# A selective scan on one core: a new order of work in a group, and four slots for delta times u times B

**Trace summary.** One profiled execution on the slowest core, in us unless ns is written; L12 is line 12 of the kernel. 1 busy time (PEld: TensorE's weight loads), 2 busy tenths in 40 slices (PEclk: granted clock), 3 DMA queues, 4 the chain that ended last, 5 costly groups with the idle time before them and its releaser, 6 DMA issues.

```text
span 4088.5 us, 45450 instructions
## 1 busy us (share of the span) xinstructions
PE 3345.1 (82%) x13712; PEld 2012.9 (49%) x13712; DVE 3628.7 (89%) x4313; ACT 2462.3 (60%) x3680; POOL 3592.1 (88%) x1756
## 2 busy tenths in 40 slices
PE   6878888878878888788888888888787887887777
PEld 2444454454554545545445454545455455454444
DVE  5989989988989889899899899989998898999896
ACT  4666656656656566566565665666665665655653
POOL 5989899898898888888898988989989889889996
PEclk8888888888989889898888888889898898988888
DMA  5445454554555555545545455555555555555453
GB/s 190 157 160 162 164 170 155 173 168 155 178 163 160 168 161 170 166 156 171 166 162 173 159 162 171 167 164 158 171 165 162 164 166 174 155 169 162 153 167 113
DMA packets 362790, 669.53 MB, mean 164 GB/s; under 512 B 40721, under 2 KB 41105, under 8 KB 361266
## 3 DMA queue, kind: packets, MB, share of 16 engines
q1 hardware_dynamic: 362546, 666.63, 50.4%
HBM read 648.64 MB, written 17.83 MB: 163 GB/s over the span
## 4 chain that ended last, share of the span: by engine, by line
PE 38%; DVE 20%; POOL 19%; issue 15%; DMA 4%; ACT 2%; SPq 0%; DVEq 0%; POOLq 0%; ACTq 0%
PE yt L331 10%; DVE src L732 10%; POOL dbu L652 10%; PE pf L366 8%; PE px L473 7%; PE pb L425 6%; POOL hp L659 5%; POOL ug L683 4%; DVE chd L741 4%; DVE ug L771 2%; DMA b_rep<-bc_dram 2%; DVE hp L732 2%; PE pf L389 2%; PE yt L402 2%; DMA c_rep<-bc_dram 1%
## 5 line engine op out<-in xcount | busy, mean ns | idle before, releaser
L652 POOL TENSOR_TENSOR dbu<-ug,b_rep 128x1024 f32<-128x1024 f32 x1024 | 2407.8, 2363 | 360.3 <-DVE hp L732 215.3
L509 ACT ACTIVATE src<-delta,a_sb 128x512 f32<-128x512 f32 x2048 | 1374.3, 688 | 1232.1 <-DVE chd L741 1092.2
L732 DVE TENSOR_TENSOR_SCAN src<-src,dbu 128x512 f32<-128x512 f32 x1408 | 1648.5, 1213 | 277.1 <-POOL dbu L652 188.9
L331 PEld LDWEIGHTS yt<-ident,chd 128*128 128x128 f32 x5632 | 788.3, 164 | 622.1 <-issue 386.6
L331 PE MATMUL yt<-ident,chd 128*128 128x128 f32 x5632 | 943.9, 315 | 172.9 <-DVE chd L741 172.9
L741 DVE TENSOR_TENSOR chd<-src,c_rep 128x512 f32<-128x512 f32 x1408 | 907.2, 674 | 0.0
L659 POOL TENSOR_TENSOR hp<-hp,c_rep 128x1024 f32<-128x1024 f32 x320 | 755.8, 2362 | 0.0
L732 DVE TENSOR_TENSOR_SCAN hp<-src,dbu 128x512 f32<-128x512 f32 x640 | 745.0, 1204 | 1.7 <-ACT src L509 1.4
L366 PE MATMUL pf<-xnt,w_xt 128*128 128x512 f32 x984 | 542.7, 670 | 46.4 <-issue 28.5
L331 PE MATMUL yt<-ident,hp 128*128 128x128 f32 x2560 | 408.8, 312 | 209.3 <-POOL hp L659 209.0
L331 PEld LDWEIGHTS yt<-ident,hp 128*128 128x128 f32 x2560 | 344.4, 161 | 391.9 <-POOL hp L659 272.0
(11 more groups left out here) (82 smaller groups left out, 2390.2 us busy)
## 6 DMA issues: line engine op xcount, KB each, us to landing
b_rep<-bc_dram SPq DMA_DIRECT2D x1024, 256.0 KB, 3.8
c_rep<-bc_dram SPq DMA_DIRECT2D x1024, 256.0 KB, 3.9
w_xt<-in_w_in SPq DMA_DIRECT2D x128, 256.0 KB, 3.9
w_zt<-in_w_in SPq DMA_DIRECT2D x128, 256.0 KB, 4.8
side<-in_x SPq DMA_DIRECT2D x96, 256.0 KB, 4.6
out<-side SPq DMA_DIRECT2D x64, 256.0 KB, 3.9
yts<-in_x SPq DMA_DIRECT2D x32, 256.0 KB, 4.0
ug<-in_factors SPq DMA_DIRECT2D x4, 1024.0 KB, 10.1
```

The source lines that it names most:

```text
L331: mm = e.matmul(yt[i][:, j, :], data[:, m % 3, i, j * P:(j + 1) * P], ident[:, :], is_transpose=True, start=False, stop=k % NS == NS - 1 a ...
L509: e.activation(src[q % 3][:, :], delta[:, tile % 4, :], ACT.Exp, bias=0.0, scale=a).then_inc(n_decay, 1)
L652: e.tensor_tensor(dbu[:, k % 3, :, :], ug[:, s:s + PAIR, :], b_rep[k % 3][:, None, :].broadcast_to([P, PAIR, TOK]), ALU.mult).then_inc(n_d ...
L732: e.tensor_tensor_scan(to, src[q % 3][:, :], dbu[:, k % 3, i, :], 0.0, ALU.mult, ALU.add).then_inc(n_scan, 1)
```

**Timings so far.**

| | before |
|---|---|
| time, median of 3 runs | 4094.95 us (4082.28 to 4098.1) |
| profiled execution, its own time | 4090.27 us |
| span in the trace | 4088.5 us |
| VectorE (DVE) busy | 3628.7 us, 89% |
| GpSimd (POOL) busy | 3592.1 us, 88% |
| TensorE (PE) busy | 3345.1 us, 82%, granted clock 0.867 |
| ScalarE (ACT) busy | 2462.3 us, 60% |
| chain that ended last | PE 38%, DVE 20%, POOL 19%, issue 15%, DMA 4% |

**Task.**

```python
xn = _layernorm(x)
xz = einsum('bld,ed->bel', xn, W_in);  u, z = split(xz, 2, axis=1)
u = silu(conv1d(u, conv_w, causal) + conv_b)
dt_r, B, C = split(einsum('bdl,ed->ble', u, W_x), [32, 48])
delta = softplus(einsum('blr,dr->bdl', dt_r, W_dt) + dt_bias);  A = -exp(A_log)
# for every token, channel d and state n:
state = state * exp(delta * A) + delta * u * B
y = sum_n state * C
y = (y + D * u) * silu(z)
s = (y @ _H) @ W_out.T
g = silu(einsum('btd,rde->bte', xn, factors) / sqrt(8) + bias)
out = x + s * g
```

**Modification.** The ring of `dbu` grows from three pairs of tiles to four: GpSimd forms the product three steps ahead of its place in the list, where it was two, and the loads of B go out six steps ahead, where it was five. The memory comes from sharing: the tiles `sp` of softplus now lie in `yts`, and the norm's input tiles of j = 2 and 3 and the second half of the x projection lie in `du`, with the waits that this needs. The steps in which GpSimd multiplies by C move by one, the accumulation of VectorE's products moves by a quarter of a step, and most of the fixed times move. The number and size of the operations stay.

```diff
-POOL_C = (1, 4, 7, 10, 13)
+POOL_C = (2, 5, 8, 11, 14)
-WINDOWS = (5.25, 14.25)
-FIRST_WINDOW = 2.25
+WINDOWS = (6.25, 15.25)
+FIRST_WINDOW = 3.25
 def norm_at(b, j):
-    return (-96 if b == 0 else -72 if b == 1 else -89.4) + .65 * j
+    return (-96 if b == 0 else -75 if b == 1 else -88.6) + .65 * j
 def x_at(b, i):
-    return (-6 + (i + 1) // 2) * NS + (1.25 if i % 2 else 9.25 if i == 0 else 8)
+    return (-6 + (i + 1) // 2) * NS + (.65 if i % 2 else 9.75 if i == 0 else 8.6)
 def taps_at(b, i):
-    return (x_at(b, i) // NS) * NS + (5.625 if x_at(b, i) % NS < 4 else 14.5)
+    return (x_at(b, i) // NS) * NS + (6.625 if x_at(b, i) % NS < 4 else 15.6)
 def z_at(b, i):
-    return (i // PAIR - 1) * NS + 2.875 if i % 2 else (i // PAIR - 2) * NS + 9.625
+    return (i // PAIR - 1) * NS + 3.2 if i % 2 else (i // PAIR - 2) * NS + 10.25
 def ffn_at(b, j):
-    return (j - 2) * NS + 11.25
+    return (j - 2) * NS + 12
-XP = -17
+XP = -15.9
 def dt_at(i):
-    return (i // PAIR - 1) * NS + (6.5, 7.25)[i % PAIR]
+    return (i // PAIR - 1) * NS + (7.1, 7.9)[i % PAIR]
 def out_at(j):
-    return PERIOD + j * NS + 4.25
+    return PERIOD + j * NS + 4.6
 def y_back_at(i):
-    return (i // PAIR + 1) * NS + (1.75, 2.6)[i % PAIR]
+    return (i // PAIR + 1) * NS + (2.2, 3)[i % PAIR]
...
-        dbu = sb("dbu", [P, 3, PAIR, TOK])
+        dbu = sb("dbu", [P, 4, PAIR, TOK])
-        sp = [sb(f"sp{i}", [P, TOK]) for i in range(2)]
+        sp = [yts[:, i, :, :].rearrange("p a b -> p (a b)") for i in range(PAIR)]
-        x_in = [side[1][:, :], side[0][:, :], yts[:, 0, :, :].rearrange("p a b -> p (a b)"),
-                yts[:, 1, :, :].rearrange("p a b -> p (a b)")]
+        x_in = [side[0][:, :], side[1][:, :], du[:, 0, :], du[:, 1, :]]
+        half = du[0:NX, 1, :]
...
 # TensorE
-                        if now == slot(x_at(b, i) + .4 * k):
+                        if now == slot(x_at(b, i) + .25 * k):
-                    if now == slot(t * NS + (1.25, 1.3)[p]):
+                    if now == slot(t * NS + (1.6, 1.65)[p]):
-                        if now == slot(out_at(j) + .4 * i):
+                        if now == slot(out_at(j) + .38 * i):
-                if part in (8, 10) and 0 <= step - 1 < STEPS and not pooled(step - 1):
-                    accumulate(step - 1, part // 2 - 4)
+                if part in (12, 14) and 0 <= step - 1 < STEPS and not pooled(step - 1):
+                    accumulate(step - 1, part // 2 - 6)
 # ScalarE
-                    if now == slot(x_at(b, i) + 1.9):
+                    if now == slot(x_at(b, i) + 1.3):
...
                         e.activation(delta[:, i % 4, :], pf[:, :], ACT.Relu, bias=ch[:, 1, i:i + 1], scale=1.0)
-                        e.wait_ge(n_delta.sem, n_delta.upto(b, max(i - 1, 0)))
-                        if i < 2:
-                            e.wait_ge(n_xdbl.sem, n_xdbl.upto(b, 1))
+                        e.wait_ge(n_yturn.sem, max(n_yturn.upto(b, i // PAIR * PAIR - PAIR), 0))
...
+                        if t == 3 and b + 2 < BATCH:
+                            e.wait_ge(n_xturn.sem, n_xturn.upto(b + 2, p + 3))
+                        elif t == 0:
+                            e.wait_ge(n_xdbl.sem, n_xdbl.upto(b, 1))
...
                         e.activation(du[:, p, :], ug[:, ring(b, i), :], ACT.Identity, bias=0.0,
                                      scale=ch[:, 2, i:i + 1]).then_inc(n_du.sem, 1)
-                    if now == slot((t + 1) * NS + (.75, .85)[p]):
+                    if now == slot((t + 1) * NS + (1.1, 1.2)[p]):
...
-                        if t == 2 and b + 2 < BATCH:
-                            e.wait_ge(n_xturn.sem, n_xturn.upto(b + 2, TT))
-                        elif t == 0 and b == 0:
-                            e.wait_ge(n_xturn.sem, n_xturn.upto(1, TT))
+                        e.wait_ge(n_delta.sem, min(n_delta.upto(b, (t + 2) * PAIR), BATCH * DT))
                         e.copy(yts[:, p, :, :], yt[p][:, :, :]).then_inc(n_yts.sem, 1)
 # GpSimd
-                if k >= 3:
-                    e.wait_ge(n_scan, PAIR * (k - 2))
-                e.tensor_tensor(dbu[:, k % 3, :, :], ug[:, s:s + PAIR, :],
+                if k >= 4:
+                    e.wait_ge(n_scan, PAIR * (k - 3))
+                e.tensor_tensor(dbu[:, k % 4, :, :], ug[:, s:s + PAIR, :],
-                    if now == slot(dt_at(i) + 1.9):
+                    if now == slot(dt_at(i) + (1.8, 2.7)[i % PAIR]):
-                    if now == slot(t * NS + (-5.3, -4.6)[p]):
+                    if now == slot(t * NS + (-6.2, -3.3)[p]):
-                    if now == slot(out_at(j) + 4.25):
+                    if now == slot(out_at(j) + 9.7):
-                if part == 0 and 0 <= step + 2 < STEPS:
-                    times_b(step + 2)
+                if part == 0 and 0 <= step + 3 < STEPS:
+                    times_b(step + 3)
 # VectorE
-                    if now == slot(y_back_at(i) + 1):
+                    if now == slot(y_back_at(i) + 1.15):
 # SyncE
-                            e.wait_ge(n_yturn.sem, n_yturn.upto(b - 2, 4))
+                            e.wait_ge(n_dua.sem, n_dua.upto(b - 2, 6))
                         e.dma_start(x_in[j], x[b, j * P:(j + 1) * P, :]).then_inc(n_xin[j].sem, 16)
-                    if now == slot(out_at(j) + 2.75):
+                    if now == slot(out_at(j) + 4.2):
-                    if now == slot(out_at(j) + 5.5):
+                    if now == slot(out_at(j) + 10.6):
-                if part == 4 and 0 <= step + 5 < STEPS:
-                    load_b(step + 5)
+                if part == 4 and 0 <= step + 6 < STEPS:
+                    load_b(step + 6)
```

More of the change, by code:

```diff
@@ L56, in x_at @@
     if b == 1:
-        return (1.25, 7.75, 10, 17.25, 23.75, 26, 33.25, 39.5)[i] - PERIOD
-    return (-6 + (i + 1) // 2) * NS + (1.25 if i % 2 else 9.25 if i == 0 else 8)
+        return (.65, 8.7, 10.5, 16.65, 24.7, 26.5, 32.65, 40)[i] - PERIOD
+    return (-6 + (i + 1) // 2) * NS + (.65 if i % 2 else 9.75 if i == 0 else 8.6)
 def taps_at(b, i):
@@ L64, in taps_at @@
     if b == 1 and i in (1, 4, 7):
-        return x_at(b, i) + 2.25
-    return (x_at(b, i) // NS) * NS + (5.625 if x_at(b, i) % NS < 4 else 14.5)
+        return x_at(b, i) + 1.5
+    return (x_at(b, i) // NS) * NS + (6.625 if x_at(b, i) % NS < 4 else 15.6)
 def x_silu_at(b, i):
@@ L73, in x_silu_at @@
     first = (taps_at(b, i) // NS) * NS
-    return first + WINDOWS[1] if taps_at(b, i) - first < 14 else first + NS + WINDOWS[0]
+    return first + WINDOWS[1] if taps_at(b, i) - first < 15 else first + NS + WINDOWS[0]
 def z_at(b, i):
     if b == 0 and i < 4:
-        return (-5, -3, 2.75, 3)[i]
-    return (i // PAIR - 1) * NS + 2.875 if i % 2 else (i // PAIR - 2) * NS + 9.625
+        return (-5, -3, 3.5, 4)[i]
+    return (i // PAIR - 1) * NS + 3.2 if i % 2 else (i // PAIR - 2) * NS + 10.25
 def z_silu_at(b, i):
@@ L91, in ffn_at @@
     if b == 0:
-        return (11.25, NS + 3.75, NS + 11.25, 2 * NS + 3.75)[j]
-    return (j - 2) * NS + 11.25
+        return (12, NS + 4.5, NS + 12, 2 * NS + 4.5)[j]
+    return (j - 2) * NS + 12
 def ffn_silu_at(b, j):
@@ L287, in program @@
         f_part.append(chd[:, 0:2, :, :].rearrange("p a b c -> p (a b) c"))
-        fold_b = [b_rep[0], b_rep[1], c_rep[0], c_rep[1], c_rep[2], c_rep[3], sp[0], sp[1]]
+        fold_b = [t[:, :] for t in b_rep[:2] + c_rep] + [w_zt[i][:, :, :].rearrange("p a b -> p (a b)") for i in range(2)]
         def ring(b, i):
@@ L560, in front @@
                     e.wait_ge(n_xproj.sem, n_xproj.upto(b, 1))
[L561 to L564, removed]
+                    if b > 0:
+                        e.wait_ge(n_dua.sem, n_dua.upto(b, 0))
+                    e.copy(half, pb[NX:2 * NX, :]).then_inc(n_half.sem, 1)
                 for i in range(DT):
@@ L572, in front @@
                         e.activation(delta[:, i % 4, :], pf[:, :], ACT.Relu, bias=ch[:, 1, i:i + 1], scale=1.0)
-                        e.wait_ge(n_delta.sem, n_delta.upto(b, max(i - 1, 0)))
-                        if i < 2:
-                            e.wait_ge(n_xdbl.sem, n_xdbl.upto(b, 1))
-                        e.activation(t[:, :], pf[:, :], ACT.Abs, bias=ch[:, 1, i:i + 1],
+                        e.wait_ge(n_yturn.sem, max(n_yturn.upto(b, i // PAIR * PAIR - PAIR), 0))
+                        e.activation(t, pf[:, :], ACT.Abs, bias=ch[:, 1, i:i + 1],
                                      scale=1.0).then_inc(n_abs.sem, 1)
@@ L579, in front @@
                         e.wait_ge(n_abs.sem, n_abs.upto(b, i + 1))
-                        e.activation(t[:, :], t[:, :], ACT.Exp, scale=-1.0).then_inc(n_exp.sem, 1)
+                        e.activation(t, t, ACT.Exp, scale=-1.0).then_inc(n_exp.sem, 1)
                     if now == slot(dt_at(i) + 1.4):
                         e.wait_ge(n_exp.sem, n_exp.upto(b, i + 1))
-                        e.activation(t[:, :], t[:, :], ACT.Ln, bias=1.0).then_inc(n_ln.sem, 1)
```

(35 more changed lines are left out.)

**Effect.** Slower: a run takes 1.4% more time than it did.

The changed kernel takes 4149.72 us (4095.55 before), a ratio of 1.0145 with a 95% interval of 1.0131 to 1.016: slower, where the prediction said 4015 us. One of its four executions was slow (4262.45 us at a granted clock of 0.797, the others 4147.8 to 4151.18 us at 0.884 to 0.885); the ratio leaves it out.

A forecast was written before the change was run, and what follows sets the result against it. The prediction took no single engine as the bound: VectorE, GpSimd and TensorE hold each other up through small rings. It summed 4095 - 95 - 10 + 25 = 4015 us, between 3930 and 4110.

The forecast's parts named there:

- the price of the new order: D times u waits for the norm's transposes in 14 batches, about 2 us each, some hidden: gives back 25 us.
- a gain of 10 us: Later accumulation of chd takes waits out of TensorE; counted as 10 us, since the chain is there in only part of a group.
- The fourth slot: GpSimd stands one product (2.36 us) further ahead at a group's end, removing about half of VectorE's dbu wait, 95 us.
- The strongest way to end slower: hp times C behind one more dbu product on GpSimd: TensorE 2.363 us late in 64 groups, 151 us, giving about 4165 us.

**Why the prediction was wrong.**

**The main cause of the slowdown: two loads in SyncE's list stood too close to their use in the new order.** Weights of the x projection: TensorE now comes to that projection 9 us earlier in three groups of four, because the last products by C and the sum of D times u, for which it used to wait, stand behind the projection now; it stood 202.3 us for the weights in all (2.0 before). With the load 1.5 steps earlier in the list the kernel took 4121.9 us instead of 4149.7. Second input tile of the norm: its load had been moved from 5.9 to 3.8 steps ahead, and VectorE, the busiest engine, stood 45.2 us for it (3.1 before). Put back, the kernel took 4116.1 us. Counted alone, the two are 28 + 33 = 61 us, no less than the whole loss of 54 us. Their lead is short because SyncE issues in the order of its list and stands at a load until the tile it overwrites is free: 919 us in all at loads of B, which stood in front of the weights, and 1761 us at loads of C, one of which stood in front of the norm's tile. The Trainium skill, "DMA: Bandwidth & Descriptors", section "Anatomy of one DMA — SWDGE (gpsimd) path", says for DMAs issued by GpSimd that the engines that move the data wait on no semaphore, the issuing sequencer does. For SyncE this trace agrees: one load of C went out at 1769.31 us, GpSimd's product that freed its tile ended at 1769.29, and the norm's tile, some loads further in the list, went out at 1771.29.

**A third, smaller one:** in the first sequence the x projection of one tile was placed 1.8 steps behind the one before, whose taps must first free the same PSUM bank (2.25 before). ScalarE stood up to 8.5 us, VectorE 6 us for decays. Moved apart by 1.05 steps, on top of the norm's load, the kernel took 4099.7 us instead of 4116.1. With all three mended the changed kernel took 4065.1 us, 0.6% below the kernel before it.

**The step that failed is the price of the new order**, which the forecast put at 25 us, for D times u waiting for the norm in the shared tile at about 2 us in each of 14 batches. That wait was 6.4 us in all 14, and another of the same sharing, before the half of the x projection that now lies there too, was 16.3 us; both are waits of ScalarE, and no run shows what they cost the kernel. The three places that the forecast did not price (the weights' load, the norm's load, the x projections of the first sequence) cost 77 us one by one, 85 together. It counted which waits go, and not what an engine that arrives earlier finds. TensorE's wait for VectorE's products by C fell from 172.9 to 14.8 us, forecast as a gain of 10 us, and its wait for the copy of yt before D times u from 151.6 to 24.4; but it waited more for weights and for VectorE, and its idle time did not fall (785.5 us of 4149.4, 743.4 of 4088.5 before). Even with the weights in time it waited 173.6 us at the projection, for VectorE's taps of the tile before, the likely reason why only 28 of the 202 us came back.

**The fourth slot, forecast at 95 us as half of VectorE's wait for dbu: its worth is not shown.** The wait fell by more than was forecast, from 188.9 to 12.2 us, but VectorE's next wait, for the decays, rose from 86.4 to 292.9. With three slots in the new order the kernel took 4254.4 us, 105 us more than with four. That this is near 95 proves nothing: the wait for dbu stayed at 12.2 us, GpSimd waited 554.6 us for scans instead of 169.3, because three steps ahead in its list it needed scans one step later than either kernel does, and most of the loss reached VectorE as waits for loads of C behind late products by C (113.0 us instead of 21.0). The new order needs the fourth slot; what the slot alone brings over the old ring was not measured.

**The strongest way to end slower, as named, had a small part at most.** It was that products by C, one place further back on GpSimd, hold TensorE for 151 us. TensorE's matmuls waited 144.0 us for them, less than the 209.0 before. Putting those products back at their old steps saved 16 us only: ScalarE's copy of yt waited half as long (103.5 us) and TensorE 6.6 us for weights, but TensorE 320.3 us for the products.

**What stays open.** With the three corrections the gain is 25 us, where 95 + 10 - 25 = 80 was forecast. VectorE still waits 187.0 + 49.1 = 236.1 us for decays, 86.4 in the kernel before. ScalarE stands 170.7 us at the gate's SiLU, for GpSimd's sum of the output, and 180.8 us at the copy of yt, ahead of the next group's decays. Taking away the first alone (the sum 2.5 steps earlier) made the second grow from 198.8 to 283.9 us and the kernel slower, 4177.0 us; that GpSimd has no room for this sum at the end of a group is the likely reason. What would free both was not tried. Nor was the start, where the first scan came at 98 to 105 us in the profiles (93.8 before).

**What to carry to other kernels.**

When an order of work makes one engine earlier, go through every load that engine uses and count the time from its issue to its use in the new order, with the stops of the issuing list in front of it; a load that had 15 us may have 5 left. A deeper ring moves the waiting to whatever stands next (here from 188.9 us for dbu to 292.9 us for decays), so price the next wait as well as the one that goes. And where a change moves many places, undo them one by one: here three of them cost 33, 28 and 16 us, and mending only these turned a loss of 54 us into a gain of 25.

**What the runs showed that was not expected.**

GpSimd's sum of the output, one operation of 1.27 us in each group, moved 2.5 steps forward in its list, cost 27 us over the kernel although GpSimd was idle 14% of the span. As far as the trace shows, it delayed a product by C, that the reuse of a tile of C, and that a load which VectorE then awaited: 103.6 us before its products by C instead of 21.0. The profile shows such a wait as "issue", and only the landing times, 0.08 us before the wait's end in 45 of 46 cases, name the load. And loads of B five steps ahead instead of six cost 177 us: GpSimd, now three steps ahead, waited 488.2 us for them instead of 74.7.
